# Two routed feed-forward layers around a top-8 attention: the attention's steps in another order on every engine, and fewer ScalarE function sets

### Which function is being tuned?

```python
def attn(x):                                   # T = 2048, D = 1024, K_TOP = 8, D_HEAD = 32
    A = causal_topk_adjacency(x, K_TOP)        # x @ x.T / sqrt(D), strictly below the diagonal, 8 largest
    q = jnp.einsum('btd,hd->bth', x, W_q)
    k = jnp.einsum('bsd,hd->bsh', x, W_k)
    score = jnp.einsum('bth,bsh->bts', q, k) / math.sqrt(D_HEAD)
    score = jnp.where(A < 0.5, -1000000000.0, score)
    score = score - jax.lax.stop_gradient(jnp.max(score, axis=-1, keepdims=True))
    attn = jax.nn.softmax(score, axis=-1)
    msg = jnp.einsum('bts,bsd->btd', attn, x)
    blended = mix * x + (1.0 - mix) * msg
    return jax.nn.gelu(blended * gain + bias, approximate=False) * scale

def ffn(x):                                    # 8 experts, D_FF = 2048, the 2 best of each token
    probs = jax.nn.softmax(jnp.einsum('td,ed->te', x, gate_w))
    weights, idx = jax.lax.top_k(probs, 2)
    weights = weights / jnp.sum(weights, axis=-1, keepdims=True)
    x1 = jax.nn.silu(jnp.einsum('td,efd->tef', x, w1))
    x3 = jnp.einsum('td,efd->tef', x, w3)
    out_all = jnp.einsum('tef,edf->ted', x1 * x3, w2)
    ...

x = x + 0.5 * ffn(layernorm(x))
x = x + attn(layernorm(x))
x = x + 0.5 * ffn(layernorm(x))
```

### Which lines change?

On every engine the parts of an attention step stand in another order. TensorE begins a step with the message product of tile s - 6, then the transposes and the scores, and takes the similarities after them; the second wait of the similarities and one of the message are for an index nearer by one. VectorE takes the row maximum and the normalizations ahead of max8 and the penalty, and the message's eviction near the front. ScalarE takes both Ln and Exp pairs first and the Exp of the scores ahead of the eviction of the similarities. GpSimd adds the message first. ScalarE's function sets are named by hand: one that holds Ln, Exp and Copy, and one for Gelu, for Silu another.

The places of the tiles of x in the attention are those of two other places of the weight ring, and SyncE's reads of eight of them stand behind a wait for the feed-forward stage's count of products rather than only behind the barrier. The second feed-forward stage begins at another place of the ring. Both first pieces of w2 are asked for early, and the early loads have a limit of 4096 elements on their last dimension. The first stage keeps its normalized rows in fewer places, and VectorE no longer waits for their way to memory. The four blocks and their barriers stay. Blocks of code that are taken out in one place and stand unchanged in another are cut to their first lines.

```diff
+EARLY = 4096
+LN_EXP = "natural_log_exp_and_others"
+SILU = "silu_and_others"
+GELU = "gelu_and_others"
...
+def place13(nth, r, k):
+
+    return (4 * nth + P13 * r + k) % RING13
+
+
+def place2(nth, r, k):
+    return (P2 * r + k) % RING2
+
...
-        self.xn1 = self.xnb[0:2] + [x.bitcast(BF16)[:, 0:D] for x in self.xt[0:14]]
+        self.xn1 = self.xnb[0:2] + [x.bitcast(BF16)[:, half * D:(half + 1) * D]
+                                    for x in self.xt[0:7] for half in range(2)]
...
-        self.q = vbf(32768, T)
-        self.k = vbf(36864, T)
-        self.simb = [vf32(40960 + 8192 * i, T) for i in range(2)]
-        self.pen = [vbf(57344 + 4096 * i, T) for i in range(2)]
-        self.x1 = [vf32((65536 if i < 8 else 155648) + 4096 * i, D) for i in range(NX1)]
+        self.x1 = [vf32((32768 if i < 8 else 155648) + 4096 * i, D) for i in range(NX1)]
+        self.q = vbf(65536, T)
+        self.k = vbf(69632, T)
+        self.simb = [vf32(73728 + 8192 * i, T) for i in range(2)]
+        self.pen = [vbf(90112 + 4096 * i, T) for i in range(2)]
...
+def early13(g, m, nth, k):
+
+    return g.dma_start(out=m.w13[place13(nth, 0, k)], in_=m.d_w13[k * 128:(k + 1) * 128, :],
+                       max_dma_last_dim=EARLY)
+
+
+def early2(g, m, nth, k):
+    return g.dma_start(out=m.w2[place2(nth, 0, k)], in_=m.d_w2[k * 128:(k + 1) * 128, :],
+                       max_dma_last_dim=EARLY)
...
-    early2(g, m, 1).then_inc(m.s_w2[place2(0, 1)], 16)
...
-                early13(g, m, k).then_inc(m.s_w13[place13(0, k)], 16)
-            early2(g, m, 0).then_inc(m.s_w2[place2(0, 0)], 16)
+                early13(g, m, 0, k).then_inc(m.s_w13[place13(0, 0, k)], 16)
+            for k in range(P2):
+                early2(g, m, 0, k).then_inc(m.s_w2[place2(0, 0, k)], 16)
...
             v.wait_ge(s_itop, NT)
-            for b in range(10, NT):
-                v.wait_ge(s_row[b], 16)
             v.wait_ge(s_const, 17)
             route_vector(v, m, r, 0)
...
         @block.scalar
         def _(a):
+            a.preload_act_table_set(LN_EXP)
             a.wait_ge(s_lm, 16)
...
 
+            a.preload_act_table_set(SILU)
             for n in range(2):
                 keep(first, n)
...
-        for name, a, n in (("row", s - 1, 1), ("qk", s - 2, 1), ("at", s - 5, 2),
+        for name, a, n in (("at", s - 5, 2), ("row", s - 1, 1), ("qk", s - 2, 1),
                            ("row3", s - 8, 1), ("gate", s - 9, 1)):
...
         @block.sync
         def _(sync):
+            sync.wait_ge(m.s_p3, NF * (2 * NR - 2))
             for b in range(NX1):
-                sync.dma_start(out=m.x1[slot[b]], in_=m.d_x[of(b), :]).then_inc(s_x[b], 16)
+                if slot[b] < 8:
+                    sync.dma_start(out=m.x1[slot[b]], in_=m.d_x[of(b), :]).then_inc(s_x[b], 16)
+            sync.wait_ge(m.s_yp, first_tile(2 * NR))
+            sync.wait_ge(m.s_put[2], 16 * (first_tile(2 * NR) // 3))
+            for b in range(NX1):
+                if slot[b] >= 8:
+                    sync.dma_start(out=m.x1[slot[b]], in_=m.d_x[of(b), :]).then_inc(s_x[b], 16)
             sync.dma_start(out=m.gain, in_=m.d_gain.broadcast_to((128, D))).then_inc(s_gain, 16)
             sync.dma_start(out=m.bias, in_=m.d_bias.broadcast_to((128, D))).then_inc(s_bias, 16)
...
             for s in range(steps):
+                a = s - 6
+                if 0 <= a < NT:
+                    g.wait_ge(s_pre, 2 * a + 2)
+                    g.wait_ge(s_tb, 2 * a + 2)
+                    g.tensor_tensor(m.tb, m.tb, m.pre[a % 2], ALU.add).then_inc(s_sum, 1)
                 a = s - 5
                 if 0 <= a < NT:
                     b, pre = ORDER[a], m.pre[a % 2]
@@ -1105,11 +1123,6 @@
                                     ALU.mult).then_inc(s_pre, 1)
                     g.wait_ge(s_pre, 2 * a + 1)
                     g.tensor_tensor(pre, pre, m.bias, ALU.add).then_inc(s_pre, 1)
-                a = s - 6
-                if 0 <= a < NT:
-                    g.wait_ge(s_pre, 2 * a + 2)
-                    g.wait_ge(s_tb, 2 * a + 2)
-                    g.tensor_tensor(m.tb, m.tb, m.pre[a % 2], ALU.add).then_inc(s_sum, 1)
                 if NX1 <= s + 3 < NT:
                     add_rows(s + 3, 0)
...
                 if s == NT + 4:
                     g.wait_ge(s_sc, NT)
                     for k in range(P13):
-                        early13(g, m, k).then_inc(m.s_w13[place13(0, k)], 16)
+                        early13(g, m, 1, k).then_inc(m.s_w13[place13(1, 0, k)], 16)
             g.wait_ge(s_msg, 2 * NT)
-            early2(g, m, 0).then_inc(m.s_w2[place2(0, 0)], 16)
+            for k in range(P2):
+                early2(g, m, 1, k).then_inc(m.s_w2[place2(1, 0, k)], 16)
             for i in range(8, NX1):
...
             thr, top8 = m.att[:, 4:5], m.att[:, 8:16]
             v.wait_ge(s_gain, 16)
             for s in range(steps):
+                a = s - 5
+                if 0 <= a < NT and ORDER[a] == 0:
+                    v.wait_ge(s_exp, a + 1)
+                    v.memset(m.attnb[a % 2][0:1, 0:128], 1.0).then_inc(s_one, 1)
+                    v.memset(m.att[0:1, 16 + a % 4:17 + a % 4], float(T)).then_inc(s_one, 1)
+                if s < NT:
+                    x1, st = m.x1[slot[s]], m.st[:, 0:12]
+                    v.wait_ge(s_add[slot[s]], 32 if s < NX1 else 64)
+                    v.bn_stats(st[:, 0:6], x1[:, 0:512]).then_inc(s_st, 1)
+                    v.bn_stats(st[:, 6:12], x1[:, 512:1024]).then_inc(s_st, 1)
+                    v.wait_ge(s_st, 2 * s + 2)
+                    v.bn_aggr(m.mv[:, 2 * s:2 * s + 2], st).then_inc(s_mv, 1)
...
+                a = s - 6
+                if 0 <= a < NT:
+                    v.wait_ge(s_rinv, 2 * a + 2)
+                    if a > 0:
+                        v.wait_ge(s_gelu, a)
+                    for half in range(2):
+                        v.wait_ge(s_msg, 2 * a + half + 1)
+                        v.scalar_tensor_tensor(m.tb[:, half * 512:(half + 1) * 512], ps[2 + half],
+                                               rf, m.gain[:, half * 512:(half + 1) * 512],
+                                               ALU.mult, ALU.mult).then_inc(s_tb, 1)
+                a = s - 5
+                if 0 <= a < NT:
+                    rsum = m.att[:, 16 + a % 4:17 + a % 4]
+                    v.wait_ge(s_exp, a + 1)
...
                 if s < NT:
+                    v.wait_ge(s_mv, s + 1)
+                    v.wait_ge(s_rs, s + 1)
+                    v.tensor_scalar(m.xn_tm[:, s * D:(s + 1) * D], m.x1[slot[s]],
+                                    m.mv[:, 2 * s:2 * s + 1], m.rs[:, s:s + 1], ALU.subtract,
+                                    ALU.mult).then_inc(s_n2, 1)
+                a = s - 4
+                if 0 <= a < NT:
+                    v.wait_ge(s_sc, a + 1)
+                    v.reduce_max(neg, m.psc[:, 0:wide[a]], axis=AX.X,
+                                 negate=True).then_inc(s_max, 1)
+                a = s - 7
+                if 0 <= a < NT:
+                    b = ORDER[a]
+                    v.wait_ge(s_rs3, a + 1)
+                    if a >= 4:
+                        v.wait_ge(s_row[ORDER[a - 4]], 32)
+                        v.wait_ge(s_tw, turn["row3", a - 4, 0] + 1)
+                    v.tensor_scalar(m.xnb[a % 4], m.x1[slot[b]], m.mv3[:, 2 * b:2 * b + 1],
+                                    m.rs3[:, b:b + 1], ALU.subtract, ALU.mult).then_inc(s_n3, 1)
                 a = s - 3
                 if 0 <= a < NT:
...
-                a = s - 4
-                if 0 <= a < NT:
-                    v.wait_ge(s_sc, a + 1)
-                    v.reduce_max(neg, m.psc[:, 0:wide[a]], axis=AX.X,
-                                 negate=True).then_inc(s_max, 1)
...
-                if s < NT:
-                    v.wait_ge(s_mv, s + 1)
-                    v.wait_ge(s_rs, s + 1)
-                    v.tensor_scalar(m.xn_tm[:, s * D:(s + 1) * D], m.x1[slot[s]],
-                                    m.mv[:, 2 * s:2 * s + 1], m.rs[:, s:s + 1], ALU.subtract,
-                                    ALU.mult).then_inc(s_n2, 1)
-                a = s - 7
-                a = s - 7
-                if 0 <= a < NT:
-                    b = ORDER[a]
...
-                a = s - 6
-                if 0 <= a < NT:
-                    v.wait_ge(s_rinv, 2 * a + 2)
-                    if a > 0:
...
             for s in range(steps):
+                if s == 0 or 0 <= s - 7 < NT:
+                    c.preload_act_table_set(LN_EXP)
                 if s < NT:
                     c.wait_ge(s_mv, s + 1)
                     c.activation(m.rs[:, s:s + 1], m.mv[:, 2 * s + 1:2 * s + 2], AF.Ln,
...
+                a = s - 7
+                if 0 <= a < NT:
+                    b = ORDER[a]
+                    c.wait_ge(s_mv3, a + 1)
+                    c.activation(m.rs3[:, b:b + 1], m.mv3[:, 2 * b + 1:2 * b + 2], AF.Ln,
```

(139 more changed lines are left out.)

105 lines of the change are left out of this document (16 added, 89 removed).

### What does the profiler show before the change?

How to read it: one execution, slowest core, us unless ns; L and a number is a source line. 1 busy time by engine, 2 the same in 40 slices (tenths; PEclk the granted TensorE clock), 3 DMA queues, 4 the chain that set the end, 5 groups by cost and what they waited for, 6 DMA issues and landing times. The chain is left out here.

```text
span 2252.3 us, 33134 instructions; the slowest of 8 cores (2213.6 to 2252.3 us)
## 1 busy us (share of the span) xinstructions
PE 1765.7 (78%) x13850; PEld 1267.2 (56%) x13882; DVE 670.2 (30%) x1371; ACT 705.0 (31%) x1132; POOL 590.0 (26%) x510
## 2 busy tenths in 40 slices
PE   2129999899999999444556664189989899999997
PEld 1117776677767777222323332067867667776765
DVE  6252221222212222034554444412212122221222
ACT  8302232222322222054544564022322222232221
POOL 2022222222222311125332233133232223222321
PEclk9999999999999999767777777589999999999999
DMA  9837799997989980491332005959999999999941
GB/s 232 179 56 135 146 176 170 175 173 146 175 167 183 165 155 20 129 203 51 89 75 52 29 33 105 185 108 160 168 157 172 156 172 156 165 171 164 178 71 22
DMA packets 69957, 305.44 MB, mean 136 GB/s; under 512 B 30635, under 2 KB 30635, under 8 KB 57520
## 3 DMA queue, kind: packets, MB, share of 16 engines
q0 software_dynamic: 57712, 268.71, 67.5%
q1 hardware_dynamic: 12096, 34.61, 4.4%
HBM read 915.70 MB, written 67.11 MB: 436 GB/s over the span
## 5 line engine op out<-in xcount | busy, mean ns | idle before, releaser
L913 PE MATMUL ps<-arena 128*128 128x0 bf16 x4096 | 539.6, 275 | 49.6 <-DVE arena L1001 47.3
L920 PE MATMUL ps<-arena 128*128 128x0 bf16 x4096 | 537.5, 275 | 0.0
L948 PE MATMUL psc<-arena 128*128 128x0 bf16 x3072 | 529.6, 334 | 0.0
L1001 DVE TENSOR_TENSOR arena<-ps,arena 128x512 bf16<-128x512 f32 (+1 forms) x512 | 284.2, 557 | 718.9 <-PE ps L920 635.2
L913 PEld LDWEIGHTS ps<-arena 128*128 128x128 bf16 x4096 | 396.1, 99 | 109.5 <-DVE arena L1001 53.9
L920 PEld LDWEIGHTS ps<-arena 128*128 128x128 bf16 x4096 | 403.1, 99 | 51.0
L948 PEld LDWEIGHTS psc<-arena 128*128 128x128 bf16 x3072 | 258.0, 98 | 265.3 <-issue 0.3
L977 ACT ACTIVATE arena<-ps 128x512 bf16<-128x512 f32 (+1 forms) x512 | 249.1, 490 | 505.0 <-PE ps L913 465.7
L986 ACT ACTIVATE arena<-psc,cs 128x512 f32<-128x512 f32 x96 | 66.0, 687 | 544.7 <-PE psc L948 485.9
L227 POOL DMA_INDIRECT arena<-w,idx x128 | 127.1, 993 | 417.2 <-PE ps L920 292.1
L1008 DVE TENSOR_SCALAR arena<-psc,cs 128x512 f32<-128x512 f32 x96 | 72.0, 751 | 507.8 <-PE psc L948 449.8
(11 more groups left out here) (247 smaller groups left out, 1119.9 us busy)
## 6 DMA issues: line engine op xcount, KB each, us to landing
arena<-w POOLq DMA_DIRECT2D x12, 2048.0 KB
arena<-x SPq DMA_DIRECT2D x32, 512.0 KB, 11.0
arena<-yrows POOLq DMA_DIRECT2D x32, 512.0 KB, 7.5
xnrows<-arena SPq DMA_DIRECT2D x32, 256.0 KB, 9.4
y<-arena SPq DMA_DIRECT2D x16, 512.0 KB, 2.6
arena<-w,idx POOLq DMA_INDIRECT x192
arena<-xnrows,gidx POOLq DMA_INDIRECT x96
yrows<-arena,sidx POOLq DMA_INDIRECT x48
```

The source lines that it names most:

```text
L913: mm = t.matmul(pa[:, 0:cap].shape_from_register(shape(r, ab)), w[:, dc * 128:(dc + 1) * 128], x[:, dc * cap:(dc + 1) * cap].shape_from_re ...
L920: mm = t.matmul(pb[:, 0:cap].shape_from_register(shape(r, ab)), w[:, 1024 + dc * 128:1024 + (dc + 1) * 128], x[:, dc * cap:(dc + 1) * cap] ...
L948: mm = t.matmul(ps[4 + 2 * (y % 2) + half].shape_from_register(size), m.h[:, f * 512 + n * 128:f * 512 + (n + 1) * 128], m.w2[place2(r, f ...
L1001: v.tensor_tensor(m.h[:, c * 512:c * 512 + N], ps[2 * (n % 2) + 1][:, 0:N], m.sil[n % 3][:, 0:N], ALU.mult).then_inc(m.s_h, 1)
```

### How long did it take before?

| | before |
|---|---|
| median of 3 runs | 2227.02 us (2224.95 to 2239.92) |
| the profiled execution | 2253.99 us, span of its slowest core (7) 2252.3 us |
| PE busy over the span | 1765.7 us, 78% |
| first stage and routing | 0 to some 145 us: PE busy 20.11 us of the first 100, DMA share 0.97 |
| the first feed-forward stage | to 936 us; in 700 to 850 us PE is busy for 145.92 of 150 us, granted clock 0.88 to 1.00 |
| the attention | 936 to some 1440 us |
| in it, 1000 to 1400 us | PE busy 235 us, DVE 188, ACT 213, POOL 146, granted clock 0.70 to 0.82 |
| the second feed-forward stage | to the end |

### Faster or slower?

Faster: a run takes 5.9% less time than it did.

| | before | after |
|---|---|---|
| median | 2233.47 us (4 runs) | 2098.03 us (2089.8 to 2113.8, 4 runs) |
| ratio | | 0.9407, 95% interval 0.9348 to 0.9466 |
| the profiled execution | 2253.99 us | 2089.8 us |

What follows compares the result with a forecast made beforehand. The prediction took the attention steps to be bound by a ring through the engines, not by one engine. From 2227 us it took 96 for the steps and 20 for the start: 2111 us, 2060 to 2168 in eight cases of ten.

Steps and rivals of the forecast that it cites:

- 96 us less in the attention's steps: Attention: sixteen steps fall from 25 to 19 us in the mean, at the clock of before, 96 us less.
- 20 in the start: First 150 us: 20 us counted of a dropped 33.2 us wait, cheaper Ln and Exp included; gathers still need the rows.
- The forecast's ring: Attention steps of 25 us: bound by a chain through the engines, similarities round to the message's eviction; the change breaks it.
- The feared stall: Attention, strongest way to slower: VectorE stalls at the message before the row maximum; steps of 27 us, kernel 2239; slower 0.02.
- three loads or 3.8 us a step: Attention: three of up to five table loads of a step go, about 3.8 us a step.
- the wait of VectorE that the change drops: First 150 us: routing waits 33.2 us for normalized rows to reach memory; the change drops this wait on VectorE.
- The early read of x: End of feed-forward stages: gives nothing, since SyncE waits up to 784 us for TensorE and can't issue before that barrier.
- The feed-forward stages stay: Feed-forward stages: their 1,600 us stay.

### Why the kernel became faster, and where the forecast was off

**The forecast and the total.** The forecast was 2111 us: 96 us less in the attention's steps and 20 in the start. Measured were 2098.03 us, with 111.1 us less in the fifteen steps and 32.7 in the start. Both terms were too small, by 28 us together, and the total came within 13 us in part by luck: outside the feed-forward stages the profiled executions differ by 142.6 us, the medians by only 129.

**The main cause is the order of a step.** With every engine's parts in the new order and the table loads left automatic, the fifteen steps of the attention fell from 361.0 to 272.3 us; with the table loads named by hand as well, to 249.9; with only these named in the old order, to 321.3. Of the 111.1 us the order gives 71.4 (over the hand-named sets) to 88.7 (alone), and the loads 22.4 (in the new order) to 39.7 (alone). Whole kernels: 0.9802 of the time before with the loads alone, 0.9458 with all of the change but the loads (so with the start's gain), 0.9407 with everything.

**That a step is a ring was read rightly, its parts only in part.** The forecast said that a step of 24 to 25 us was a ring, a loop in which each engine waits for another, and not the work of one engine. On the slowest cores TensorE was busy for 215 of 360 us in the fifteen steps, and for 199 of 252 after, at a mean granted clock of 0.77 and 0.79, so its work and its clock hardly changed and it was its idle time that went. The similarities' wait for their evictions went from 47.6 us to 2.0. The forecast's ring ran from the last similarities over max8, penalty, scores, row maximum, Exp, copies, Ln and Exp to the message's eviction.

The traces show another one. The scores were not in it: they ran early, and max8 and the penalty ran beside a message before as well. But its other half was missed: in a narrow step (1048.68 to 1071.24 us in the slowest core) the message's eviction is followed by GpSimd's sum, by Gelu, by the residual and its statistics on VectorE and by another Ln and Exp, and only then does ScalarE evict the similarities that max8 waits for. In a wide step the message was ready at 1293.87 us and was evicted from 1299.81 on, behind a normalization that waited for ScalarE's Exp of the scores, its copies, two table loads, Ln and Exp; TensorE waited for a copy behind the same loads and began the similarities at 1301.69.

The new order makes this eviction near the front of VectorE's step, and lets the row maximum and the Exp of the scores run beside the similarities. Which of these moves gives how much is read from the traces only: no run moved one alone. The feared stall, VectorE held at the message while its row maximum is due, did not make a step longer: the maximum is taken while TensorE has similarities to do.

**The size was off by 15 us.** The forecast took a step of 25 us before, 19 us after (between 15 for the narrow and 20 for the wide ones), and sixteen of them. The spacing of GpSimd's sums, in the mean of the cores, was 24.1 us before: 21.9 to 31.9, then 26.2 down to 10.5. After it is 16.7: 13.8 to 14.5 us in the narrow steps (after a first one of 10.9), 20.2 to 21.6 in the five widest, and 11.4 to 14.9 in the last three. So fifteen spacings fell by 7.4 us each, where the forecast had sixteen by 6. The wide steps were guessed well. What was left out is that the last three have no similarities left and that the narrow ones come below 15. The narrow steps are now near VectorE's own work, busy for 42.28 of 50 us, and the widest near TensorE's, busy for 45.28 of 50 us at a granted clock of 0.75.

**Fewer table loads.** Forecast were three loads or 3.8 us a step of ScalarE's time. The fifteen steps have 66 loads before and 30 after, so 2.4 fewer in the mean of a step, or 3.1 us. Taken out of the old order, they gave 39.7 / 15 = 2.6 us a step of the kernel's. That is in the mean what the two loads of 1.283 us take that stood ahead of the residual's normalization, but it is spread unevenly, from nothing in the last step to 5.5 us in a wide one. In the new order they still give 22.4 / 15 = 1.5 us. That Ln and Exp can share one set is what the Trainium skill says on the page "ScalarE: Activation LUTs", under "Table sets: the hidden batching unit"; the trace agrees, Exp follows Ln after 0.33 us with no load between.

**The start gained 32.7 us, not 20, and in two ways of which the forecast named one.** The forecast gave it to the wait of VectorE that the change drops (33.2 us), and counted only 20 because GpSimd's gathers would go on waiting for the rows. The limit of 4096 elements on the early loads stands nowhere in it. Each of the two does most of the job alone: with the wait put back but the early loads limited, the feed-forward stage began at 128.1 us; with the limit taken out but the wait dropped, at 132.5, though there the gathers did wait for the rows, until 121.3 us; with neither, and only cheaper Ln and Exp, at 159.1 against 160.5 before. They do not add up. The limit works because the stores of the rows no longer stand behind the weights: SyncE hands over its sixteen stores in 33 us and not in 96, and they are in memory before the gathers' indices exist. The Trainium skill, "DMA: Bandwidth & Descriptors", section "Queues, rings and completion order", says that each transfer engine goes round its queues packet by packet. The traces agree: between 50 and 65 us GpSimd's queue and SyncE's moved 159 and 158 packets without the limit, 2.34 and 0.29 MB, and 788 and 790 with it, 1.60 and 1.44 MB.

**What holds the start at 128 us is the transfers.** Routing at 50, 74.4 or 74.8 us, and the second piece of w2 asked for at 31 or at 83 us, all gave 127.8 to 129.6. In the kernel after the transfers are busy for 0.99 of the first 127 us, and between 100 and 127 us no compute engine works. GpSimd's part of the first stage ends with a drain, 27.5 us long in the slowest core, and no engine passes the barrier before it. In the traces of all seven kernels, on every core, this drain ends 0.9 to 1.5 us after the last packet of GpSimd's queue, and until then each kernel has moved the same 25.83 MB. What the change took away is the time in which that queue lay idle: 39.8 us before (from 100.6 us on, mean of the cores), 39.7 with only the function sets by hand, 9.9 without the limit, 0.2 in the kernel after. That fewer bytes would open the stage earlier follows from this, but no run with fewer bytes was made.

**The early read of x gives nothing, as forecast.** SyncE waits 776.6 us at the barrier of a feed-forward stage, and its reads of x are issued at 885.12 us, when the barrier opens. The lead-in of the attention is shorter by 4.7 us; with only the function sets by hand it was 93.0 us for 92.4, so this comes with the rest of the change, and no run shows with which part.

**A loss that was not forecast.** From the last sum to the second feed-forward stage the kernel takes 85.9 us for 80.0. On every core the early weights are asked for 8.2 us ahead of the last sum before and 4.2 after, since GpSimd now makes its two products for the last tile (2.6 and 2.35 us) between the sum before and that request. From that request to the stage it is 88.2 and 90.1 us. So 4 of the 5.9 us are the later request. The other 1.9 us go with the limit on the early loads: without it the time from the request to the stage is 88.2 us again, in one profile. Asking for the second piece of w2 late does not bring them back (91.5 us).

**The feed-forward stages stay.** They show 5.4 and 5.8 us less in the profile after, but the kernel with only the function sets named by hand, whose feed-forward stages issue the same work, shows the same: 756.0 and 769.4 us against 755.5 and 770.9. These 11 us belong to the profiled execution of before and not to the change.

### What carries over to other kernels?

When a software pipeline's step is much longer than any engine's work in it, write down which result each engine waits for, follow it once all the way round, and put the part whose input is oldest first. Here the orders of all engines were moved together, and no run shows what one alone would give. Count table loads only where they stand between two waits: 2.4 loads fewer, 3.1 us of ScalarE's time, gave 1.5 to 2.6 us a step. Before crediting one removed wait, look for a second change that removes its cause, and for the next limit behind it: here three kernels with routing or a load at other times all came to 128 to 130 us, the length of the transfers.

### What did the runs show that was not expected?

A store queue can be starved by loads with large packets on another queue, as both queues moved the same number of packets here: without the limit of 4096 elements on the last dimension of the early loads, SyncE took 96.09 us to hand over sixteen stores of 256 KB, with it 33.03 us (both on core 3). And a barrier can wait for transfers that no instruction of the stage waits for: a feed-forward stage opened some 28 us after the last instruction on any compute engine had run, 127.62 against 98.96 us, while GpSimd's drain stood until its queue's transfers had ended, at a share of 0.91 of the time from 100 us on.
